# Weights of three stages issued one stage early, and the shared expert's weights kept on chip

### What is the reference?

```python
def reference(x, ...):
    x = _layernorm(x + _L0_attn_ref(x, w_attn, b_attn, w_proj, b_proj))      # causal attention, 16 heads, RoPE
    x = _layernorm(x + _L0_ffn_ref(x, W_r, W_k, W_v, mu_r, mu_k))            # mixing with the previous token
    x = _layernorm(x + _L1_attn_ref(x, in_proj_weight, in_proj_bias, rel_pos_keys, out_w, out_b))  # attention over the batch axis
    x = _layernorm(x + _L1_ffn_ref(x, gate_w, shared_gate_w, shared_gate_up_w, shared_down_w,
                                   expert_gate_up_w, expert_down_w))
    return x

def _L0_ffn_ref(x, W_r, W_k, W_v, mu_r, mu_k):
    x_prev = jnp.concatenate([jnp.zeros((B, 1, C), x.dtype), x[:, :-1, :]], axis=1)
    xr = mu_r * x + (1.0 - mu_r) * x_prev
    xk = mu_k * x + (1.0 - mu_k) * x_prev
    r = jax.nn.sigmoid(jnp.einsum('btc,dc->btd', xr, W_r))
    k = jnp.einsum('btc,dc->btd', xk, W_k)
    return r * jnp.einsum('btc,dc->btd', jnp.square(jax.nn.relu(k)), W_v)

def _L1_attn_ref(query, ...):
    qkv = jnp.einsum('tbe,fe->tbf', query, in_proj_weight) + in_proj_bias
    ...
    scores = jnp.einsum('btd,bsd->bts', q, k) + jnp.einsum('btd,tsd->bts', q, rel_k)
    attn = jnp.einsum('bts,bsd->btd', jax.nn.softmax(scores, axis=-1), v)
    return jnp.einsum('tbe,oe->tbo', attn, out_w) + out_b

def _L1_ffn_ref(...):
    gu = x @ shared_gate_up_w
    shared = _silu(gu[:, :Is]) * gu[:, Is:] @ shared_down_w
    shared = shared * jax.nn.sigmoid(x @ shared_gate_w)
    # 64 experts, top 8 of each token, at most 128 tokens in one expert; later ones are dropped
    ...
    return y + shared
```

### Which lines change?

Three classes hold the constants of mixing, of the attention over the batch and of the shared expert in scopes of their own, which outlive a stage. Each has a `load` that the stage ahead calls: attention issues the loads of mixing after its first three steps' loads, mixing issues those of the attention over the batch behind its first two tiles, and the attention over the batch issues those of the shared expert behind its bias rows. The routing and the finish use the same copy of the shared expert's weights. In the attention over the batch, TensorE turns the weights ahead of its wait for the stage's other constants. Three more scopes end: one after mixing, one after the attention over the batch, one at the end of the kernel. Blank lines are left out of the diff.

```diff
@@ -102,6 +102,64 @@
     def sems(self, name, n):
         return [self.sem(f"{name}{i}") for i in range(n)]
+class MixConstants:
+    COUNT = 3 + 3 + 2
+    def __init__(self, m):
+        self.ident = m.sb("ident", [P, P])
+        self.wp = m.sb("wp", [P, CC, C])
+        self.bias = m.sb("bias", [P, C])
+        self.w_raw = m.sb("w_raw", [P, 3, CC, C])
+        self.mu = m.sb("mu", [P, 2, CC])
+        self.const_in = m.sem("const_in")
+    def load(self, sp, w_proj, b_proj, w_r, w_k, w_v, mu_r, mu_k, c_ident):
+        sp.dma_start(self.wp[:, :, :], w_proj.rearrange("(k p) n -> p k n", p=P)).then_inc(self.const_in, 16)
+        sp.dma_start(self.ident[:, :], c_ident).then_inc(self.const_in, 16)
+        sp.dma_start(self.bias[:, :], b_proj.partition_broadcast(P)).then_inc(self.const_in, 16)
+        for i, ww in enumerate((w_r, w_k, w_v)):
+            sp.dma_start(self.w_raw[:, i, :, :], ww.rearrange("(k p) c -> p k c", p=P)).then_inc(self.const_in, 16)
+        for i, ww in enumerate((mu_r, mu_k)):
+            sp.dma_start(self.mu[:, i, :], ww.rearrange("(k p) -> p k", p=P), allow_slow_non_contiguous=True).then_inc(self.const_in, 16)
+class AxisConstants:
+    COUNT = 3
+    def __init__(self, m):
+        self.ident = m.sb("ident", [P, P])
+        self.w_raw = m.sb("w_raw", [P, 6, C])
+        self.wo_raw = m.sb("wo_raw", [P, CC, C])
+        self.const_in = m.sem("const_in")
+    def load(self, sp, w_in, w_out, c_ident):
+        sp.dma_start(self.ident[:, :], c_ident).then_inc(self.const_in, 16)
+        sp.dma_start(self.w_raw[:, :, :], w_in.rearrange("(k p) c -> p k c", p=P)).then_inc(self.const_in, 16)
+        sp.dma_start(self.wo_raw[:, :, :], w_out.rearrange("(k p) c -> p k c", p=P)).then_inc(self.const_in, 16)
+class SharedExpert:
+    COUNT = 2
+    def __init__(self, m):
+        self.wgu = m.sb("wgu", [P, CC, 2 * SHARED])
+        self.wd = m.sb("wd", [P, FF, C])
+        self.const_in = m.sem("const_in")
+    def load(self, sp, w_gu, w_down):
+        sp.dma_start(self.wgu[:, :, :], w_gu.rearrange("(k p) f -> p k f", p=P)).then_inc(self.const_in, 16)
+        sp.dma_start(self.wd[:, :, :], w_down.rearrange("(k p) c -> p k c", p=P)).then_inc(self.const_in, 16)
 def phase_qkv(nc, x, w_attn, b_attn, c_ident, c_cos, c_sin, q_parts, v_aug):
@@ -354,7 +412,7 @@
         return self.lap + self.k // self.LAP
-def phase_attention(nc, q_parts, v_aug, c_identb, c_mask_q, y_heads, inv_d):
+def phase_attention(nc, q_parts, v_aug, c_identb, c_mask_q, y_heads, inv_d, load_next):
@@ -545,6 +603,7 @@
             for n in range(AHEAD):
                 load(Step(0, n), 0, n)
             rows(Step(0, 0), NU + 1)
+            load_next(sp)
             def body(s, first, more):
                 uses, base = ring_uses(first, more), ring_base(s)
@@ -806,7 +865,7 @@
     body(Half(laps - 1, 1), 0)
-def phase_mix(nc, x, y_heads, w_proj, b_proj, w_r, w_k, w_v, mu_r, mu_k, c_ident, x_mid):
+def phase_mix(nc, x, y_heads, held, x_mid, load_next):
     xs = x.rearrange("b (u j p) c -> b u p j c", u=2, j=JT, p=P)
@@ -815,12 +874,8 @@
     STEPS = 2 * B
     with ExitStack() as ctx:
         m = Scope(nc, ctx, "mix")
-        ident = m.sb("ident", [P, P])
-        wp = m.sb("wp", [P, CC, C])
-        bias = m.sb("bias", [P, C])
-        w_raw = m.sb("w_raw", [P, 3, CC, C])
+        ident, wp, bias, w_raw, mu, const_in = held.ident, held.wp, held.bias, held.w_raw, held.mu, held.const_in
         wT = m.sb("wT", [P, 3, CC, C])
-        mu = m.sb("mu", [P, 2, CC])
         one_mu = m.sb("one_mu", [P, 2, CC])
         yin = [m.sb(f"yin{u}", [P, CC, HALF]) for u in range(2)]
         xin = [m.sb(f"xin{u}", [P, JT, C]) for u in range(2)]
@@ -848,7 +903,6 @@
         ps_k = m.ps("ps_k", [P, CC, HALF])
         ps_r = m.ps("ps_r", [P, JT, C])
-        const_in = m.sem("const_in")
         preset = m.sem("preset")
         w_turned, w_set = m.sem("w_turned"), m.sem("w_set")
         step_in = m.sems("step_in", 2)
@@ -866,25 +920,18 @@
         x2_set = m.sem("x2_set")
         x2_out = m.sems("x2_out", 2)
         block = ctx.enter_context(nc.Block())
-        CONSTS = 3 + 3 + 2
+        CONSTS = held.COUNT
         NORM = 4
         @block.sync
         def _(sp):
-            sp.dma_start(wp[:, :, :], w_proj.rearrange("(k p) n -> p k n", p=P)).then_inc(const_in, 16)
-            sp.dma_start(ident[:, :], c_ident).then_inc(const_in, 16)
-            sp.dma_start(bias[:, :], b_proj.partition_broadcast(P)).then_inc(const_in, 16)
-            for i, ww in enumerate((w_r, w_k, w_v)):
-                sp.dma_start(w_raw[:, i, :, :], ww.rearrange("(k p) c -> p k c", p=P)).then_inc(const_in, 16)
-            for i, ww in enumerate((mu_r, mu_k)):
-                sp.dma_start(mu[:, i, :], ww.rearrange("(k p) -> p k", p=P), allow_slow_non_contiguous=True).then_inc(const_in, 16)
-
             def load(s):
                 sp.dma_start(yin[s.slot][:, :, :], ys[s.uses, s.slot]).then_inc(step_in[s.slot], 16)
                 sp.dma_start(xin[s.slot][:, :, :], xs[s.uses, s.slot]).then_inc(step_in[s.slot], 16)
             load(Half(0, 0))
             load(Half(0, 1))
+            load_next(sp)
             def body(s, more):
                 if more == 2:
@@ -1093,7 +1140,7 @@
             halves(dve, B, body)
-def phase_axis0(nc, x_mid, w_in, b_in, rel, w_out, b_out, c_ident, x_att, slots_x):
+def phase_axis0(nc, x_mid, b_in, rel, b_out, held, x_att, slots_x, load_next):
@@ -1121,10 +1168,8 @@
     last = Half((STEPS - 1) // 2, 1)
     with ExitStack() as ctx:
         m = Scope(nc, ctx, "ax0")
-        ident = m.sb("ident", [P, P])
+        ident, w_raw, wo_raw = held.ident, held.w_raw, held.wo_raw
         ones = m.sb("ones", [P, P], BF16)
-        w_raw = m.sb("w_raw", [P, 6, C])
-        wo_raw = m.sb("wo_raw", [P, CC, C])
         wi = m.sb("wi", [P, CC, F])
         wo = m.sb("wo", [P, CC, C])
         rel_bd = m.sb("rel_bd", [P, HC, REL])
@@ -1179,7 +1224,7 @@
         zeros_out = m.sem("zeros_out")
         split_set, rows_in = m.sem("split_set"), m.sem("rows_in")
         block = ctx.enter_context(nc.Block())
-        CONSTS = 7 + HC
+        CONSTS = 4 + HC
         SOFT = 5
         @block.sync
@@ -1193,9 +1238,6 @@
             sp.dma_start(bias_in[:, FK:F], bias[:, FD:FD + C]).then_inc(const_in, 16)
             sp.dma_start(bias_q[:, :], b_in[0:C].rearrange("(k p) -> p k", p=P), allow_slow_non_contiguous=True).then_inc(const_in, 16)
             sp.dma_start(bias_in[:, F:F + C], b_out.rearrange("(a n) -> a n", a=1)).then_inc(const_in, 16)
-            sp.dma_start(ident[:, :], c_ident).then_inc(const_in, 16)
-            sp.dma_start(w_raw[:, :, :], w_in.rearrange("(k p) c -> p k c", p=P)).then_inc(const_in, 16)
-            sp.dma_start(wo_raw[:, :, :], w_out.rearrange("(k p) c -> p k c", p=P)).then_inc(const_in, 16)
             def load(s):
                 sp.dma_start(xin[s.slot][:, :, :], xs[s.n]).then_inc(x_in[s.slot], 16)
@@ -1293,8 +1336,7 @@
         @block.tensor
         def _(pe):
-            pe.wait_ge(const_in, 16 * CONSTS)
-            pe.wait_ge(preset, 6)
+            pe.wait_ge(held.const_in, 16 * held.COUNT)
             for k in range(6):
                 at_least(pe, w_set, k - 1)
                 for c in range(CC):
@@ -1306,6 +1348,8 @@
                     mm = pe.transpose(ps_q[:, S1 // 2 * k, c * P:(c + 1) * P], wo_raw[:, k, c * P:(c + 1) * P], ident[:, :])
                 mm.then_inc(w_turned, 1)
+            pe.wait_ge(const_in, 16 * CONSTS)
+            pe.wait_ge(preset, 6)
             for k in range(CC):
                 for c in range(CC):
                     pe.matmul(ps_in[:, c, k * HC * REL:(k + 1) * HC * REL], w_raw[:, k, c * P:(c + 1) * P],
@@ -1592,7 +1636,7 @@
     return s.n if isinstance(s.n, int) else N
-def phase_route(nc, x_att, gate_w, shared_gate_w, w_gu, w_down, c_ident, c_before, c_expert, slots_x, base_d, slot_d, weight_d):
+def phase_route(nc, x_att, gate_w, shared_gate_w, held, c_ident, c_before, c_expert, slots_x, base_d, slot_d, weight_d):
@@ -1611,8 +1655,7 @@
         first_slot = m.sb("first_slot", [P, E])
         GATE = E + 1
         wg = m.sb("wg", [P, CC, GATE])
-        wgu = m.sb("wgu", [P, CC, 2 * SHARED])
-        wd = m.sb("wd", [P, FF, C])
+        wgu, wd = held.wgu, held.wd
         xres = m.sb("xres", [P, JT, C])
         gate_th, gate = m.sb("gate_th", [P, JT]), m.sb("gate", [P, JT])
         th = [m.sb(f"th{i}", [P, HALF]) for i in range(2)]
@@ -1670,7 +1713,7 @@
         beats = m.sem("beats")
         sent = m.sem("sent")
         block = ctx.enter_context(nc.Block())
-        CONSTS = 6
+        CONSTS = 4
         TOP, INDEX, INDEX_F, ONEHOT, CHOSEN_F, SHIFT, CHOSEN = range(1, 8)
         OVER, PLACE, FULL, PLACE_ALL, PICKED, SLOT_F, SLOT, KEPT, EX_SUM, EX_INV, SHARE, WEIGHT = range(1, 13)
@@ -1685,8 +1728,6 @@
             sp.dma_start(wg[:, :, 0:E], gate_w.rearrange("(k p) e -> p k e", p=P)).then_inc(const_in, 16)
```

(27 more changed lines are left out.)

### What did one profiled run look like?

The page is one execution under the profiler, slowest core; times in us unless marked ns, Lnnn a source line. Parts: engine busy times, 40 slices in busy tenths (PEclk is TensorE's granted clock), DMA queues, the critical chain, the costliest instruction groups (busy, mean ns, idle before and its releaser), DMA issues. The chain is left out here.

```text
span 3128.1 us, 48838 instructions
## 1 busy us (share of the span) xinstructions
PE 2449.2 (78%) x13688; PEld 1437.5 (46%) x13688; DVE 2214.6 (71%) x3855; ACT 1185.4 (38%) x2079; POOL 1564.6 (50%) x2146
## 2 busy tenths in 40 slices
PE   7887699999999999578885777776467774879644
PEld 4554243434434444156654655554245542755322
DVE  6776687878878788156551999999959996224535
ACT  2332166666666666445551222222111110431113
POOL 6777233333333333333320487888706776247762
PEclk9988699999999999889996999888578887889767
DMA  4544433333333332222325011111033323974215
GB/s 137 182 161 164 127 96 96 108 91 104 108 89 107 103 100 82 65 65 81 90 64 196 14 41 41 40 40 44 24 96 118 99 74 91 339 257 143 60 38 162
DMA packets 295092, 323.39 MB, mean 103 GB/s; under 512 B 56707, under 2 KB 242553, under 8 KB 292854
## 3 DMA queue, kind: packets, MB, share of 16 engines
q1 hardware_dynamic: 273654, 287.04, 29.5%
q0 software_dynamic: 21248, 33.95, 3.6%
HBM read 221.94 MB, written 122.69 MB: 110 GB/s over the span
## 5 line engine op out<-in xcount | busy, mean ns | idle before, releaser
L729 DVE TENSOR_REDUCE att_neg<-att_ps_ring 128x1 f32<-128x512 f32 (+3 forms) x1216 | 745.6, 656 | 187.1 <-PE att_ps_ring L631 151.4
L698 ACT ACTIVATE att_probs<-att_ps_t 128x1024 f32<-128x1024 f32 (+3 forms) x768 | 582.2, 808 | 365.7 <-PE att_ps_t L648 361.0
L628 PE MATMUL att_ps_ring<-att_K,att_Q 96*128 96x512 bf16 (+3 forms) x1536 | 455.5, 339 | 30.4 <-DMA att_V<-v_aug 28.3
L648 PE MATMUL att_ps_t<-att_Q,att_K 99*128 99x512 bf16 (+3 forms) x1536 | 357.5, 328 | 19.8 <-issue 14.2
L662 PE MATMUL att_ps_o<-att_probs,att_V 128*32 128x512 f32 (+3 forms) x3072 | 331.5, 504 | 1.7 <-POOL att_probs L605 1.0
L604 POOL TENSOR_TENSOR att_beat<-att_idle 128x1 f32<-128x1 f32 x512 | 100.1, 196 | 418.2 <-ACT att_probs L698 418.0
L628 PEld LDWEIGHTS att_ps_ring<-att_K,att_Q 96*128 96x128 bf16 x1536 | 146.3, 99 | 337.9 <-DVE att_neg L729 227.1
L1266 POOL TENSOR_TENSOR ax_pv<-ax_v,ax_pr 128x2048 f32<-128x2048 f32 x60 | 221.0, 3683 | 15.2 <-DVE ax_o L1532 13.4
L1753 POOL DMA_INDIRECT slots_x<-rt_to_send,rt_to_slot x160 | 188.5, 1178 | 49.4 <-issue 49.4
L605 POOL TENSOR_SCALAR_AFFINE_SELECT att_probs<-att_probs 128x256 f32<-128x256 f32 x512 | 208.2, 407 | 0.2
L631 PE MATMUL att_ps_ring<-att_mask_q,att_identb 128*128 128x128 bf16 x1024 | 205.2, 225 | 0.0
(11 more groups left out here) (249 smaller groups left out, 4708.7 us busy)
## 6 DMA issues: line engine op xcount, KB each, us to landing
q_parts<-qkv_parts SPq DMA_DIRECT2D x64, 384.0 KB, 3.5
att_Q<-q_parts SPq DMA_DIRECT2D x192, 128.0 KB, 2.6
att_K<-q_parts SPq DMA_DIRECT2D x192, 128.0 KB, 2.7
v_aug<-qkv_va SPq DMA_DIRECT2D x16, 1024.0 KB
att_V<-v_aug SPq DMA_DIRECT2D x32, 512.0 KB, 4.5
att_inv_wide<-inv_d SPq DMA_DIRECT2D x32, 512.0 KB
ex_wgu<-fn_expert_gate_up_w_dram SPq DMA_DIRECT2D x64, 256.0 KB, 4.2
qkv_xin<-in_L_attn_x_dram SPq DMA_DIRECT2D x16, 512.0 KB, 6.5
```

The lines of the kernel that those rows point to most:

```text
L628: mm = pe.matmul(bank[:, at * w:(at + 1) * w], Q[s.slot][0:KROWS, j, i * P:(i + 1) * P], K[s.slot][0:KROWS, j, HALF * c:HALF * c + w], sta ...
L648: mm = pe.matmul(ps_t[:, hp, x, 0:w], K[s.slot][0:KROWS + SPLITS, j, kt * P:(kt + 1) * P], Q[s.slot][0:KROWS + SPLITS, j, q0:q0 + w], star ...
L698: act.activation(probs[:, a % BUFS, 2 * hp:2 * hp + 2, 0:w], ps_t[:, hp, :, 0:w], ACT.Exp, scale=SCALE).then_inc(exp_done, 1)
L729: dve.tensor_reduce(neg[:, c, :].rearrange("p (j i) -> p j i", i=KT)[:, heads.start:heads.stop, i], bank[:, 0:len(heads) * w].rearrange("p ...
```

### What were the times without the change?

| | |
|---|---|
| time, median of 3 runs | 3135.66 us (3126.72 to 3136.13) |
| the profiled execution: its time, its span | 3129.52 us, 3128.1 us |
| TensorE matmul, busy | 2449.2 us (78%) |
| VectorE, busy | 2214.6 us (71%) |
| GpSimd, busy | 1564.6 us (50%) |
| ScalarE, busy | 1185.4 us (38%) |
| mean granted clock of TensorE | 0.878 |
| device memory | 110 GB/s over the span |
| first work of mixing | 1318.6 us |
| first work of the attention over the batch | 1657.5 us |
| first work of routing | 2288.9 us |
| first work of the finish | 2790.8 us |

### What did the forecast say?

No engine was taken to bound the four stage starts, only constants landing. Gains 7.5 + 7.5 + 3.5 + 0.2 less 3 for scope ends make 15.7 us; from 3135.66 that gives 3120, likeliest 3118 us, range 3105 to 3129.

### Did it help?

Run time went down by 0.63%.

The change makes the kernel faster. The median went from 3132.61 us (8 runs, 3126.72 to 3139.34) to 3111.1 us (8 runs, 3109.3 to 3120.25). The ratio after to before is 0.9937 with a 95% interval of 0.9925 to 0.9949, which is 19.7 us less (16.0 to 23.5 us, ratio times 3132.61). The profiled execution of after has a span of 3108.0 us, that of before 3128.1 us.

The account below looks back on a forecast made before the run.

Parts of the forecast that it names:

- Mixing, forecast 7.5 us: Mixing's start: the 8.4 us wait for constants goes, the first tile lands 6 to 7 us in; gain 7.5 us.
- The attention over the batch, forecast 7.5 us: Batch attention's start: weights turned ahead, tables and biases land near 1666 and set the pace; gain 7.5 us.
- Routing and finish, forecast 3.5 and 0.2 us: Routing's 4.46 us before first logits shrink, gaining 3.5 us; finish gains 0.2 us, GpSimd's gather staying behind long memsets.
- Scope ends, forecast 3 us: Three more scope ends, each a clearing of semaphores and a barrier, cost about 1 us each.
- The way to a loss: Scope ends cost 6.04 us each, early loads delay attention's first transfers 6 us: 3141 us; chance of slower 0.04.

### Why was the prediction right, and where its terms were off?

The forecast was 3118 us (3105 to 3129) and faster, and the kernel took 3111.1 us. The direction and the range held. Two of the terms of the sum were off in size: the gain of the attention over the batch was put too small, and the cost of the scope ends too large.

**The cause.** At the starts of mixing, of the attention over the batch and of routing the engines stood and waited for constants to land, and what follows moved forward with the start. These waits are what the change takes away. In the finish the wait was not the one that counted. With the same held tiles and scopes but every load back in its own stage, no gain was left: the kernel took 3.1 us more than before (-1.3 to +7.5). The average stage lengths, scope ends included, in the profiles of eight kernels (before, the whole change, and six that make a part of it or none) show where the gain lies. Mixing took 338.5 us with its own loads and 331.9 us with early ones, 6.7 us less; the attention over the batch 631.2 and 621.1 us, 10.2 us less; routing 373.7 and 369.7 us, 4.1 us less, with a spread of 2 to 4 us; the finish 337.2 and 336.9 us, 0.3 us less. Together that is 21.2 us, and 19.7 us (16.0 to 23.5) were timed. The Trainium skill, in "DMA: Bandwidth & Descriptors", section "Rules for kernel authors", advises to issue a transfer early and to wait on its semaphore late so that its fixed setup cost overlaps with compute; by that rule, the traces agree: the 8.4 us that TensorE stood in front of mixing's weights are 0 when they are loaded in attention.

**Mixing, forecast 7.5 us.** The step was that the constants' wait goes and the first data tile then sets the pace, 6 to 7 us after the stage's start. The tile landed 5.8 us after it, the first projection started there, and it started 8.0 us sooner in the stage than before. Some of that was lost right behind: the sixteen products of the first projection took 6.43 us instead of 5.91 us, and the stage with its scope end was 6.5 us shorter in the whole change (338.9 to 332.4 us). With mixing's part taken out of the whole change the kernel gained 12.5 us and not 19.7, so that part was worth 7.2 us by the estimates. With mixing's constants loaded early and nothing else changed, the kernel was only 1.9 us faster (between 5.0 us faster and 0.9 us slower), although the stage was 8.0 us shorter in the profile. That disagreement is not settled. Each of the two estimates is uncertain by 3 us or more, so part of it may be noise. Attention was 1006.6 us long in that profile and 1000.5 us in that of before, but it varied from 1000.5 to 1005.1 us in kernels that load nothing early. The early loads did not hold it up while they ran: the first of attention's 32 reciprocals on VectorE came 87.5 us after its start with them and 87.1 us without, and the twentieth at 648.8 and 650.5 us.

**The attention over the batch, forecast 7.5 us: too small a term.** The step was that the tables and biases, which stay in the stage, land about 8.5 us after its start and set the pace. They landed at 7.7 us, and the products with them started 8.5 us sooner than before. The stage then gained a further 2 us. The forecast had no term for it: TensorE's granted clock rose to 1.00 about 4 us after the first projection began and no longer about 9 us after it. The last section tells it. The early loading is also not all of the gain: with nothing loaded early, but this stage's weights loaded first in their own stage and waited for alone, the stage was 6.8 us shorter and the kernel 8.1 us faster (4.7 to 11.6).

**Routing and finish, forecast 3.5 and 0.2 us.** The first logits came 3.7 us sooner in the stage, and the stage was 4.1 us shorter on average. With the shared expert's part alone left out of the change, the kernel was 14.7 us faster and not 19.7. In the finish GpSimd's first work on the data came 0.16 us sooner, since a memset of 13.79 us stands in front of it in any case; TensorE's first products with the gate's weight came 3.2 us sooner (7.8 instead of 11.0 us after the start), and the stage was only 0.3 us shorter. The finish shows that a load taken off a start is worth nothing where another engine is held as long by something else.

**Scope ends, forecast 3 us: too large a term.** From the issue of mixing's last store to the first work of the next stage it took 3.84 us before (1653.68 to 1657.52) and 4.22 us after (1648.93 to 1653.15), 0.38 us more:

```profile
1653.68 0.38 SPq L894 DMA_DIRECT2D x_mid<-mix_x  x1
```

```profile
1648.93 0.38 SPq L941 DMA_DIRECT2D x_mid<-mix_x  x1
```

Behind the attention over the batch it was 0.36 us more (5.27 and 5.63 us from the last store's issue), and at the kernel's end 0.38 us more (6.19 and 6.57 us from the last norm's start). By these profiles the three ends cost 1.1 us together and not 3.

**The way to a loss** needed scope ends of 6 us each and an attention held up by 6 us. An end cost 0.38 us, and in the whole change attention took 1001.2 us against 1000.5 us before. A cost of the early loads or their tiles of 1 to 3 us there is neither shown nor shut out: attention took 1004.1 us on average in the three profiles with early loads in it and 1003.1 us in the five without.

The too large cost and the too small gain both pushed the forecast the same way, and the kernel came out some 7 us faster than the likeliest time. About 4 us of this are the size of the change (19.7 us against 15.7). Most of the rest is no matter of the mechanism: the forecast started from a median of 3135.66 us in three runs, and in eight runs the kernel before had 3132.61 us.

### What carries over to other kernels?

In a kernel of stages with barriers between them, look at the first 15 us of each stage: what the chain that sets the stage's pace waits for there is paid in full, once per stage. Issue the stage's weights in the stage ahead, in tiles that outlive it, and give what is used first its own semaphore; in the attention over the batch the order and the semaphore alone brought two thirds of the stage's gain. Check first which wait would end last once the weights are there: mixing fell back on its data tile, the attention over the batch on its small tables and biases, and the finish gained almost nothing behind a long memset.

### What did the runs show of the hardware that was not expected?

TensorE's clock gave back 2 us that no wait explains. The view by stretches lists, for each window in us, its length, TensorE's busy time, the count of its instructions, the granted clock (0.50 is 1.2 GHz and 1.00 is 2.4 GHz), the DMA share and GB/s. First the whole change, from the start of the attention over the batch at 1653.15; its first tile is projected from 1673.15 on:

```profile
1653.15:1673.15 20.00, 9.13 (x32) 0.50 0.39 108
1673.15:1678.15 5.00, 4.17 (x12) 0.63 0.87 273
1678.15:1683.15 5.00, 5.00 (x29) 1.00 1.04 393
```

Then the kernel with the scopes alone and the loads back in their stages, where the stage starts at 1662.00 and the projections at 1690.50:

```profile
1662.00:1690.50 28.50, 8.79 (x32) 0.50 0.39 117
1690.50:1695.50 5.00, 4.17 (x11) 0.50 1.05 406
1695.50:1700.50 5.00, 5.00 (x18) 0.62 1.06 406
1700.50:1705.50 5.00, 4.17 (x24) 1.00 1.05 405
```

With the early loads the full clock is there about 4 us after the first projection starts (a mean of 0.63 over the first 5 us), with the loads in the stage about 9 us after it. The same four products of the second part of the tile, in the timelines of the two kernels, took 1.03 us and 1.92 us:

```profile
1678.19 1.03 PE L1373 MATMUL ax_ps_in<-ax_wi,ax_xT 128*128 128x256 f32 x4
```

```profile
1695.84 1.92 PE L1373 MATMUL ax_ps_in<-ax_wi,ax_xT 128*128 128x256 f32 x4
```

So VectorE's first product came 48.2 us after the stage's start with the change and 58.7 us with the loads back. That is 10.5 us, where the projections had started 8.5 us sooner. The view by tile of each kernel, first start behind the durations:

```profile
L1525 DVE TENSOR_TENSOR ax_prod<-ax_ps_q,ax_kd x64: 2228/2282/2304, 1701.3 to 2183.0; 128x2048 f32<-128x2048 f32 x64
```

```profile
L1525 DVE TENSOR_TENSOR ax_prod<-ax_ps_q,ax_kd x64: 2227/2282/2306, 1720.7 to 2201.1; 128x2048 f32<-128x2048 f32 x64
```

The engine's busy time ahead of the projections was about the same (9.13 and 8.79 us). With the change TensorE turns weights from the stage's first moment on, but this is not what it takes. With nothing loaded early and only this stage's weights loaded first and waited for alone, TensorE began to turn them 6.5 us after the stage's start and 16.7 us ahead of the projections, as far ahead as with the loads back (16.9 us), and the clock still came up about 4 us into the projections (the mean of 0.57 ahead of them holds a spell of about 3 us at full clock, which was over before they began):

```profile
1663.04:1686.29 23.25, 8.12 (x32) 0.57 0.49 143
1686.29:1691.29 5.00, 4.17 (x11) 0.56 1.06 406
1691.29:1696.29 5.00, 5.00 (x28) 1.00 1.05 406
```

Its same four products took 1.03 us, and VectorE's first product came 28.3 us behind the first projection, as with the whole change (28.2 us) and not as with the loads back (30.2 us):

```profile
1691.42 1.03 PE L1331 MATMUL ax_ps_in<-ax_wi,ax_xT 128*128 128x256 f32 x4
```

Over the eight profiles, the full clock came 3.7 to 4.4 us into the projections in the four kernels in which the turning did not wait for the tables and biases, and 8.8 to 9.4 us into them in the four in which it did. What in the pattern of the work makes the difference stays open.

Also not expected: the small loads are quick. The eight strided loads of the tables and the four of biases were all on chip 1.65 us after the issue of the last one (1659.24 to 1660.89).
